# A new order of the filler steps in a decoder layer's scan loop

## The chip, the cores and the metric

The kernel runs on one core of a Trainium2 chip. The metric is the device time of one execution in microseconds. The core has five engines with an instruction queue each: TensorE (PE, with its weight loads shown as PEld), VectorE (DVE), ScalarE (ACT), GpSimd (POOL) and SyncE (SP, which issues the DMAs here). They meet only through semaphores.

## The reference

A decoder layer over 8 batches of 512 tokens with 256 features, in float32. Three sublayers follow each other, each with a residual and a layer norm behind it:

```python
x = _layernorm(x + _L0_attn_ref(x, ...), axis=-1)             # a Mamba block
x = _layernorm(x + _L0_xattn_ref(x, ctx_1024, ...), axis=-1)  # slot attention, 3 rounds of a GRU cell
x = _layernorm(x + _L0_ffn_ref(x, ...), axis=-1)              # squared relu FFN, then 5 spiking steps
```

The Mamba block projects x to u and z, runs a causal convolution of width 4 and a silu over u, and then for each of 512 channels and 16 states the recurrence h[t] = exp(dt[t] * A) * h[t-1] + dt[t] * B[t] * u[t], with y[t] the sum over the states of h[t] * C[t]. y (plus u * D) is gated by silu(z) and projected back. Slot attention repeats three times: a norm of the slots, scores against 64 context rows, a softmax over the slots' axis, a weighted sum, and a GRU cell with reset gate r, update gate z and candidate n. The FFN is 256 to 1024 to 256 with relu squared; five spiking steps then turn y into a count.

## The kernel before

The kernel is a software pipeline over the batches. Iteration i does the Mamba part of batch i, the slot attention of batch i-1, the FFN of batch i-2 and the spike count of batch i-3, and prepares u and the layer norm of batch i+1. Iterations 0 to 2 fill the pipeline one part at a time, iterations 3 to 6 are a hardware loop, iteration 7 is the last with a scan, and a drain with an order of its own follows. At the end of each iteration all engines meet (`meet`).

Inside an iteration the frame is the scan: 4 chunks of 128 channels by 8 pairs of states make 32 groups g. For each group ACT issues the decay (two exponentials, L1175), DVE a multiply (L1435) and a scan over 2 x 512 time steps (L1444), POOL the product with C (L519), and PE, two positions later, sums the states by transposing matmuls (`hsum`, L808) in the bank `py`. When the 8 pairs of a chunk are done, ACT copies the sum (L1195), PE turns it back (`y_back`, L820) and DVE adds u * D (L1477). Three limits tie them: ACT's decay of group g waits for scan g-3, DVE's scan g waits for `hsum` g-4, and POOL's product g for scan g.

All other work is cut into steps and dropped between these frame instructions. `plan` is a table from (engine, position) to a list of steps; position g comes after group g's frame work on that engine, on DVE ("mid", g) comes between scan g and multiply g+1, and (g) after that multiply. `take` issues the steps of a position. Each engine works its own list in order, so a step that waits holds up everything behind it on its engine. A step's name is followed by the attention round (0 to 2) or the FFN half, and a part number:

- slots: `norm` (PE L639, ACT L1073), `score` (DVE L1367), `weigh` (ACT L1079), `soft` (DVE L1373), `colsum` (PE L646), `recol` (DVE L1379), `spread` (PE L651), `renorm` (DVE L1385), `gate_h` (PE L661), `gate_x` (PE L666, ACT L1082), `cand_h` (PE L670), `hold` (DVE L1390), `cand_x` (PE L676), `cand` (ACT L1141, POOL L488 and L491), `final` (PE L703, L707)
- z half of the Mamba projection: `zed` (PE L742, ACT L1130, DVE L1347)
- FFN: `up` (PE L773, ACT L1098 relu and L1100 square), `down` (PE L781, ACT L1103 or DVE L1355). `up`, `down`, `zed` and `y_back` share the one bank `pc`
- next batch: `turn` (PE L567), `u` (PE L575), `conv` (DVE L1313), `silu` (ACT L1012), `outp` (PE L754), `outr` (PE L722), `xp` (PE L581)

`gate_x` and `cand_x` contract 64 rows; part 0 and 1, or 2 and 3, use different halves of the array's rows. The tail of an iteration is the two `y_back` halves (L827), DVE's L1469 and L1473, `outp(3)`, `xp`, the statistics on DVE (L1286) and the norm (L1297).

Of the kernel before, what the change touches and what calls it, by code (L numbers as in the profile page):

```python
# [104 lines left out]
def decoder_layer(nc, bc_dram, x, ctx_in, cols_d, w_inT, w_xT, w_dtT, w_outT, wq_d, wk_d, wv_d, wihT, whhT, w_fcT, w_prT, out):  # L105
    with ExitStack() as ctx:
        def sb(name, shape, dt=F32):
            return ctx.enter_context(nc.sbuf_tensor(name, shape, dt))
# [209 lines left out]
        at("act", ("start", ("ctx", 0)), ("head", ("load",), ("ctx", 1)),
                      (0, ("ctx", 2), ("sq", 0), ("ctx", 3), ("rest",), ("sp_exp",), ("norm", 0), ("x2t", 0)), (1, ("sp_ln",)),
                      (2, ("weigh", 0), ("x2t", 1), ("zed", 0)), (4, ("zed", 1)),  # L320
                      (5, ("gate_x", 0, 0), ("gate_x", 0, 1), ("reset", 0), ("gate_x", 0, 2), ("gate_x", 0, 3)), (6, ("keep", 0)),
                      (7, ("out_norm",), ("zed", 2)), (8, ("cand", 0), ("zed", 3)), (10, ("up", 0, 0), ("sq", 1)), (11, ("norm", 1), ("up", 0, 1)),
                      (12, ("up", 0, 2), ("up", 0, 3)), (13, ("weigh", 1), ("next_norm",)),
                      (15, ("gate_x", 1, 0), ("gate_x", 1, 1), ("reset", 1), ("gate_x", 1, 2)), (16, ("gate_x", 1, 3), ("keep", 1), ("down", 0, 1)),
                      (18, ("down", 0, 3)), (19, ("cand", 1), ("up", 1, 0)), (20, ("turn",), ("sq", 2)), (21, ("up", 1, 1), ("norm", 2), ("up", 1, 2)),
                      (22, ("up", 1, 3)), (23, ("weigh", 2), ("gate_x", 2, 0)), (25, ("gate_x", 2, 1)), (26, ("reset", 2)),
                      (27, ("gate_x", 2, 2), ("gate_x", 2, 3), ("keep_x2",)), (28, ("keep", 2)), (30, ("cand", 2), ("final", 0)),
                      (32, ("u", 0), ("u", 1), ("u", 2)), (33, ("u", 3), ("gate_table",)), (34, ("silu", 0), ("final", 1), ("silu", 1)),
                      ("end", ("silu", 2), ("silu", 3)))
        at("dve", ("start", ("spike", 0), ("ctx", 0), ("spike", 1), ("ctx_norm",)), ("head", ("spike", 2), ("spike", 3), ("spike", 4)),  # L330
                      (("mid", 0), ("spike", 5)), (("mid", 2), ("score", 0)), (("mid", 3), ("soft", 0)), (3, ("soft2", 0), ("recol", 0)),
                      (("mid", 4), ("zed", 0)), (4, ("out_stats",)), (("mid", 5), ("renorm", 0)), (("mid", 6), ("zed", 1)), (6, ("out_shift",)),
                      (7, ("hold", 0)), (("mid", 8), ("zed", 2)), (("mid", 9), ("zed", 3)), (("mid", 12), ("score", 1)), (12, ("next_stats",)),
                      (("mid", 13), ("soft", 1), ("next_shift",)), (13, ("soft2", 1)), (("mid", 14), ("recol", 1)), (14, ("renorm", 1)),
                      (17, ("hold", 1)), (("mid", 22), ("score", 2)), (("mid", 24), ("soft", 2), ("soft2", 2)), (24, ("recol", 2)),
                      (("mid", 25), ("renorm", 2)), (25, ("down", 1, 1)), (("mid", 28), ("hold", 2)), (28, ("down", 1, 3)), (31, ("conv", 0, 0)),
                      (("mid", 32), ("conv", 0, 1), ("conv", 0, 2), ("conv", 2, 0)), (33, ("final", 0), ("final", 1)),
                      ("end", ("conv", 2, 1), ("conv", 2, 2)))
# [1318 lines left out]
```

## Time and profile before

| | us |
|---|---|
| median of 3 runs | 1557.25 |
| lowest, highest | 1556.33, 1557.73 |
| the profiled execution | 1557.25 |
| its span, first to last instruction | 1555.5 |
| mean granted clock of PE | 0.921 of full |

Times in the rows are microseconds from the start of the span. The layer norm that ends an iteration (L1297) starts at 180.62, 352.95, 528.82, 705.17, 881.44, 1058.86, 1236.34 and 1413.93, so an iteration from the third on takes 176 to 178 us; the drain takes the rest. The stretch 1061 to 1238 is iteration 6, called the steady one here. In a row of the time order the first number is the start, the second the busy time, and a bracket gives the idle time of the engine ahead of it and what ended it; the next start tells more of a matmul's cost than its own duration, since matmuls are pipelined.

### The profile page before, as it was taken

What the parts mean: (1) busy time and instruction counts of PE and PEld (TensorE: products, weight loads), DVE (VectorE), ACT (ScalarE), POOL (GpSimd) and SP (SyncE); (2) the same over time, 40 slices, a digit from 0 to 9 for tenths busy, and PEclk for the clock granted to TensorE, in tenths of its full rate; (3) what the DMA queues carried; (4) which work ended last, traced back from release to release, by engine and by line L of the source; (5) the groups of instructions that cost most, each with busy time, mean ns of one, the idle gap of its engine ahead of it and who ended that gap; (6) DMA issues with size and microseconds to landing.
All of it is one profiled execution on the core that took longest, in us unless ns stands there. A gap on an engine that the chain in (4) does not pass through costs nothing. (4 is left out here: it accounts for less than half of the span.)

```text
span 1555.5 us, 16668 instructions
## 1 busy us (share of the span) xinstructions
PE 1332.5 (86%) x5624; PEld 804.0 (52%) x5624; DVE 1289.1 (83%) x1463; ACT 993.6 (64%) x1581; POOL 878.7 (56%) x470
## 2 busy tenths in 40 slices
PE   5565887696999889996999889996999879988996
PEld 3344544463566545663466545664465545555354
DVE  3999689886988899888988899988989789983545
ACT  5543476557776577757776578757777478744732
POOL 0766267754877367753867367763767457760000
PEclk8775899897999899998999899998999989998999
DMA  7633353316332353316332253315323163320000
GB/s 245 234 127 130 102 200 118 113 54 233 122 109 95 119 183 133 120 46 233 121 116 100 81 206 133 123 55 205 135 108 121 45 216 135 114 77 0 7 7 27
DMA packets 64292, 188.50 MB, mean 121 GB/s; under 512 B 6256, under 2 KB 22000, under 8 KB 64240
## 3 DMA queue, kind: packets, MB, share of 16 engines
q1 hardware_dynamic: 64240, 187.84, 34.5%
q8 instruction: 28, 0.46, 0.1%
q14 instruction: 24, 0.20, 0.0%
HBM read 183.10 MB, written 4.72 MB: 121 GB/s over the span
## 5 line engine op out<-in xcount | busy, mean ns | idle before, releaser
L519 POOL TENSOR_TENSOR reg_a<-reg_a,cb 128x1024 f32<-128x1024 f32 (+1 forms) x256 | 611.9, 2396 | 305.5 <-DVE reg_a L1444 305.2
L1444 DVE TENSOR_TENSOR_SCAN reg_a<-reg_a,pb 128x1024 f32<-128x1024 f32 x256 | 584.8, 2284 | 27.7 <-ACT reg_a L1175 12.5
L1175 ACT ACTIVATE reg_a<-dt,neg_a 128x511 f32<-128x511 f32 x512 | 335.4, 710 | 44.0 <-DVE reg_a L1444 43.0
L1435 DVE TENSOR_TENSOR pb<-bb,pb 128x1024 f32<-128x1024 f32 x256 | 314.1, 1227 | 16.4 <-DMA bb<-bc_rows 1.1
L808 PE MATMUL py<-ident,reg_a 128*128 128x128 f32 x1984 | 273.3, 286 | 51.0 <-POOL reg_a L519 50.8
L808 PEld LDWEIGHTS py<-ident,reg_a 128*128 128x128 f32 x1984 | 239.3, 148 | 144.4 <-issue 71.2
L661 PE MATMUL px<-hT,whh 128*128 128x512 f32 x252 | 120.7, 616 | 0.0
L1082 ACT ACTIVATE xs<-px,half_b 128x512 f32<-128x512 f32 x63 | 41.7, 685 | 121.0 <-PE pb L666 87.1
L773 PE MATMUL pc<-x2T,w_fc 128*128 128x512 f32 x192 | 93.7, 611 | 7.6 <-DVE sz L1347 7.1
L781 PE MATMUL pc<-w_pr,reg_m 128*128 128x256 f32 x384 | 89.9, 382 | 3.4 <-ACT reg_m L1100 3.4
L742 PE MATMUL pc<-xnT,w_in 128*128 128x512 f32 x128 | 78.6, 747 | 15.3 <-DVE sz L1347 13.9
L661 PEld LDWEIGHTS px<-hT,whh 128*128 128x128 f32 x252 | 45.4, 194 | 69.0 <-issue 65.7
L781 PEld LDWEIGHTS pc<-w_pr,reg_m 128*128 128x128 f32 x384 | 70.7, 190 | 20.0 <-issue 7.4
L666 PE MATMUL px<-ex,vw 64*128 64x512 f32 x126 | 62.9, 641 | 3.4 <-DVE ex L1385 3.1
L504 POOL TENSOR_TENSOR dt<-dt,reg_y 128x512 f32<-128x512 f32 x32 | 40.7, 1284 | 41.9 <-ACT reg_y L1164 41.9
L754 PE MATMUL pb<-w_out,reg_y 128*128 128x256 f32 x256 | 58.6, 383 | 0.0
L491 POOL TENSOR_TENSOR hT<-xs 128x512 f32<-128x512 f32 x42 | 53.3, 1269 | 3.3
L773 PEld LDWEIGHTS pc<-x2T,w_fc 128*128 128x128 f32 x192 | 32.6, 190 | 40.5 <-issue 29.4
L754 PEld LDWEIGHTS pb<-w_out,reg_y 128*128 128x128 f32 x256 | 48.7, 193 | 9.3 <-issue 3.3
L482 POOL TENSOR_TENSOR xs<-xs,hT 128x1024 f32<-128x1024 f32 x21 | 49.8, 2370 | 6.5 <-ACT xs L1089 6.4
L488 POOL TENSOR_TENSOR xs<-xs,silu 128x512 f32<-128x512 f32 x42 | 53.4, 1272 | 0.0
L1098 ACT ACTIVATE reg_m<-pc 128x512 f32<-128x512 f32 x48 | 28.5, 594 | 35.1 <-PE pc L773 35.0
(277 smaller groups left out, 2306.5 us busy)
## 6 DMA issues: line engine op xcount, KB each, us to landing
bb<-bc_rows SPq DMA_DIRECT2D x256, 512.0 KB, 3.6
cb<-bc_rows SPq DMA_DIRECT2D x64, 512.0 KB, 6.5
xin<-x_in SPq DMA_DIRECT2D x8, 512.0 KB, 3.4
xs<-x_in SPq DMA_DIRECT2D x8, 512.0 KB, 3.3
x_out<-reg_m SPq DMA_DIRECT2D x5, 512.0 KB, 3.0
w_in<-w_inT_in SPq DMA_DIRECT2D x1, 1024.0 KB, 7.3
w_fc<-w_fcT_in SPq DMA_DIRECT2D x1, 1024.0 KB, 10.9
w_pr<-w_prT_in SPq DMA_DIRECT2D x1, 1024.0 KB, 13.2
```

The costliest lines, as they stand in the source:

```text
L488: pool.tensor_tensor(nn[:, at], nn[:, at], one_z[:, at], ALU.mult).then_inc(s["nz_done"], 1)
L519: pool.tensor_tensor(h[:, g % HR, 0:n], h[:, g % HR, 0:n], cb[:, 2 * q:2 * q + n], ALU.mult).then_inc(s["hc_done"], 1)
L661: pe.matmul(gate_bank[j], whh[:, e, j * P:(j + 1) * P], hT[:, e], start=(e == 0), stop=False)
L666: pe.matmul(gate_bank[j], vw[rows, (j // 2) * P:(j // 2 + 1) * P], ex[rows], start=False, stop=True).then_inc(s["x_full"], 1)
L742: mm = pe.matmul(pc[:], w_in[:, e, (DT + c) * P:(DT + c + 1) * P], xnT[:, e], start=(e == 0), stop=(e == ET - 1))
L754: mm = pe.matmul(op_bank(i2), yv[:, c, i2 * P:(i2 + 1) * P], w_out[:, c], start=(c == 0 and i2 % 2 == 0), stop=(c == DT - 1), skip_group_c ...
L773: mm = pe.matmul(unit_bank(half, "up", j, mamba), w_fc[:, e, f * P:(f + 1) * P], x2T[:, e], start=(e == 0), stop=(e == ET - 1))
L781: mm = pe.matmul(bank[:, (i2 % 2) * E:(i2 % 2 + 1) * E], hid[:, j, i2 * P:(i2 + 1) * P], w_pr[:, half * UPS + j], start=(j == 0), stop=(j ...
L808: mm = pe.matmul(py[:, cols_], h[:, g % HR, j, cols_], ident[:], is_transpose=True, start=(q == 0 and j == 0 and i2 == 0), stop=(q == PAIR ...
L1175: ins = act.activation(d_a[:, g % DR, j, 1:], dt[:, c, 1:], ACT.Exp, scale=neg_a[:, c * NS + n + j:c * NS + n + j + 1])
L1435: dve.tensor_tensor(pb[:, 1:3, :], bb[:, g % HB], pb[:, 0:1, :].to_broadcast([P, 2, L]), ALU.mult).then_inc(s["mul_done"], 1)
L1444: dve.tensor_tensor_scan(h2[:, g % HR], d_a2[:, g % DR], pb[:, 1:3, :].rearrange("p a t -> p (a t)"), 0.0, ALU.mult, ALU.add).then_inc(s[" ...
```

## The change

Only the table `plan` changes. No step is added or removed, none changes its instructions, and the waits inside each step stay. The steps of PE, ACT, DVE and POOL get other positions, here two lines of PE's as an example:

```diff
-                      (20, ("turn",), ("up", 1, 1), ("norm", 2), ("gate_h", 2, 0)), (22, ("up", 1, 2)), (23, ("up", 1, 3)),
+                      (20, ("up", 1, 0), ("up", 1, 1), ("turn",)), (21, ("norm", 2), ("gate_h", 2, 0)), (22, ("up", 1, 2)), (23, ("up", 1, 3)),
...
-                      (27, ("cand_h", 2, 0), ("cand_h", 2, 1), ("down", 1, 2)), (28, ("cand_x", 2, 0)), (29, ("cand_x", 2, 1), ("down", 1, 3)),
+                      (27, ("gate_x", 2, 2), ("gate_x", 2, 3), ("cand_h", 2, 0), ("cand_h", 2, 1)), (28, ("cand_x", 2, 0), ("down", 1, 3)),
```

The other moves that matter below: on PE `cand_h(0,1)` goes from position 6 to 7 behind `zed(2)`; the pairs `gate_x(1,2)`, `(1,3)` and `gate_x(2,2)`, `(2,3)`, each split by a position, stand together; `outp(0)` and `outr` go to 32 and `outp(1)` to 33 (before 33, 34 and 34). On ACT `cand(0)` goes behind `zed(3)`, and `gate_x(2,0)` from 23 to 25. On DVE `score(1)` goes from ("mid", 12) to ("mid", 13), `score(2)` from ("mid", 22) to ("mid", 23), `conv(2,1)` and `conv(2,2)` from "end" to ("mid", 33) and ("mid", 34). On POOL `dt` comes earlier and `keep(0)` later, behind the product of group 8. Two lines of the table fall away, so every line of the code behind it has a number lower by 2 in the changed kernel.

PE from the y back of chunk 1 on (positions 18 to 22; L808 is `hsum`, 8 matmuls a group; L773 `up`, L567 `turn`, L639 and L640 `norm(2)`, L661 `gate_h(2,0)`), before:

```order
L808 MATMUL py<-ident,reg_a 128x128 x8
L773 MATMUL pc<-x2T,w_fc 128x512 x2
L808 MATMUL py<-ident,reg_a 128x128 x16
L567 MATMUL px<-ident,st 128x128 x8
L773 MATMUL pc<-x2T,w_fc 128x512 x2
L639 MATMUL px<-hT,gT 64x512
L640 MATMUL px<-xs,ones 64x512
L639 MATMUL px<-hT,gT 64x512
L640 MATMUL px<-xs,ones 64x512
L661 MATMUL px<-hT,whh 128x512 x2
L808 MATMUL py<-ident,reg_a 128x128 x16
L773 MATMUL pc<-x2T,w_fc 128x512 x2
```

and now (each line number is 2 lower):

```order
L806 MATMUL py<-ident,reg_a 128x128 x24
L771 MATMUL pc<-x2T,w_fc 128x512 x4
L565 MATMUL px<-ident,st 128x128 x8
L806 MATMUL py<-ident,reg_a 128x128 x8
L637 MATMUL px<-hT,gT 64x512
L638 MATMUL px<-xs,ones 64x512
L637 MATMUL px<-hT,gT 64x512
L638 MATMUL px<-xs,ones 64x512
L659 MATMUL px<-hT,whh 128x512 x2
L806 MATMUL py<-ident,reg_a 128x128 x8
L771 MATMUL pc<-x2T,w_fc 128x512 x2
```

`up(1,0)` and `(1,1)` now stand together behind three `hsum`, and an `hsum` stands ahead of `norm(2)`.

PE at positions 27 to 29 (L676 is `cand_x`, L781 `down`), before:

```order
L781 MATMUL pc<-w_pr,reg_m 128x256 x4
L808 MATMUL py<-ident,reg_a 128x128 x8
L676 MATMUL pb<-ex,vw 128x512
L808 MATMUL py<-ident,reg_a 128x128 x8
L676 MATMUL px<-ex,vw 128x512
L781 MATMUL pc<-w_pr,reg_m 128x256 x4
```

and now:

```order
L806 MATMUL py<-ident,reg_a 128x128 x8
L674 MATMUL pb<-ex,vw 128x512
L779 MATMUL pc<-w_pr,reg_m 128x256 x4
L806 MATMUL py<-ident,reg_a 128x128 x8
L674 MATMUL px<-ex,vw 128x512
L806 MATMUL py<-ident,reg_a 128x128 x8
```

The last `down` was behind both `cand_x` and is now ahead of the second one and of the `hsum` between them.

PE at the end of iteration 7 (L754 is `outp`, L722 `outr`, L795 the last `hsum`, L827 the y back by halves), before:

```order
L808 MATMUL py<-ident,reg_a 128x128 x16
L795 MATMUL py<-ident,reg_a 128x128 x8
L754 MATMUL pb<-w_out,reg_y 128x256 x4
L827 MATMUL pc<-ident,reg_y 128x128 x2
L827 MATMUL pb<-ident,reg_y 128x128 x2
L722 MATMUL pb<-xs,ident 128x256 x4
L754 MATMUL pb<-w_out,reg_y 128x256 x12
```

and now:

```order
L806 MATMUL py<-ident,reg_a 128x128 x16
L752 MATMUL pb<-w_out,reg_y 128x256 x4
L720 MATMUL pb<-xs,ident 128x256 x4
L793 MATMUL py<-ident,reg_a 128x128 x8
L752 MATMUL pb<-w_out,reg_y 128x256 x4
L825 MATMUL pc<-ident,reg_y 128x128 x2
L825 MATMUL pb<-ident,reg_y 128x128 x2
L752 MATMUL pb<-w_out,reg_y 128x256 x8
```

`outp(0)` and `outr` moved ahead of the last `hsum`, and `outp(1)` ahead of the y back.

## Rows read from the trace of the kernel before

**Rows 1.** Part 1 of the page: busy us, share of the span, instructions.

```profile
PE 1332.5 (86%) x5624; PEld 804.0 (52%) x5624; DVE 1289.1 (83%) x1463; ACT 993.6 (64%) x1581; POOL 878.7 (56%) x470
```

**Rows 2.** Windows: stretch, us, then busy us of PE, PEld, DVE, ACT, POOL; clock.

```profile
1061.00:1238.00 177.00, 160.79 (x694) 96.20 (x694) 156.99 (x175) 124.80 (x200) 113.08 (x59) 0.95 0.37 128
1238.00:1416.00 178.00, 153.04 (x662) 92.64 (x662) 148.07 (x154) 115.70 (x185) 111.94 (x58) 0.93 0.36 125
```

**Rows 3.** DVE's waits in one iteration: line, releaser, total us, times, longest.

```profile
DVE y_sb L1355 <- PE pc L781: 4.8, 1, 4.8
DVE sz L1347 <- ACT sz L1130: 2.0, 2, 1.7
DVE reg_y L1477 <- PE pc L820: 1.7, 1, 1.7
DVE reg_a L1444 <- ACT reg_a L1175: 1.4, 1, 1.4
```

**Rows 4.** DVE in order of time, 1061 to 1240: start, us, line [idle before <-releaser].

```profile
1122.39 1.23 DVE L1435 TENSOR_TENSOR pb<-bb,pb 128x1024 f32<-128x1024 f32 x1
1123.53 0.74 DVE L1477 SCALAR_TENSOR_TENSOR reg_y<-u,cols,pc 128x512 f32<-128x512 f32 x1
...
1149.80 1.23 DVE L1435 TENSOR_TENSOR pb<-bb,pb 128x1024 f32<-128x1024 f32 x1
1151.11 2.29 DVE L1444 TENSOR_TENSOR_SCAN reg_a<-reg_a,pb 128x1024 f32<-128x1024 f32 x1
...
1209.68 0.69 DVE L1355 TENSOR_TENSOR y_sb<-y_sb,pc 128x512 f32<-128x512 f32 x1 [4.84 <-PE pc L781]
...
1236.34 1.90 DVE L1297 TENSOR_SCALAR x<-pb,post_mv,post_rstd 128x256 f32<-128x256 f32 x4 [1.12 <-POOL post_rstd L471]
```

**Rows 5.** PE in order of time, the same iteration.

```profile
1089.01 3.58 PE L742 MATMUL pc<-xnT,w_in 128*128 128x512 f32 x4 [0.27 <-ACT x2T L1152]
...
1094.00 1.98 PE L742 MATMUL pc<-xnT,w_in 128*128 128x512 f32 x4 [0.54 <-DVE sz L1347]
...
1104.61 1.13 PE L666 MATMUL px<-ex,vw 64*128 64x512 f32 x4
...
1148.69 1.12 PE L666 MATMUL px<-ex,vw 64*128 64x512 f32 x2
1149.75 1.09 PE L808 MATMUL py<-ident,reg_a 128*128 128x128 f32 x8
...
1184.40 1.02 PE L646 MATMUL px<-sums,ex 64*128 64x1 f32 x8 [0.30 <-DVE sums L1373]
...
1217.66 3.70 PE L575 MATMUL px<-xnT,w_in 128*128 128x512 f32 x8 [0.30 <-ACT x L1147]
...
1232.96 2.74 PE L581 MATMUL py<-u,w_x 128*128 128x512 f32 x6
```

**Rows 6.** POOL in order of time, the same iteration.

```profile
1168.75 9.32 POOL L519 TENSOR_TENSOR reg_a<-reg_a,cb 128x1024 f32<-128x1024 f32 x4
```

**Rows 7.** ACT in order of time, the same iteration.

```profile
1120.91 0.60 ACT L1098 ACTIVATE reg_m<-pc 128x512 f32<-128x512 f32 x1 [0.64 <-PE pc L773]
```

**Rows 8.** PE in order of time, end of the last scan iteration.

```profile
1399.69 1.97 PE L795 MATMUL py<-ident,reg_a 128*128 128x128 f32 x8 [1.17 <-POOL reg_a L519]
1401.45 2.59 PE L754 MATMUL pb<-w_out,reg_y 128*128 128x256 f32 x8
...
1404.32 1.89 PE L722 MATMUL pb<-xs,ident 128*128 128x256 f32 x8
1406.05 5.34 PE L754 MATMUL pb<-w_out,reg_y 128*128 128x256 f32 x24
```

**Rows 9.** DVE in order of time, the same stretch.

```profile
1410.56 1.63 DVE L1286 BATCH_NORM_STATS2 post_st<-pb 128x6 f32<-128x256 f32 x4 [4.72 <-PE pb L754]
```

**Rows 10.** PE in order of time, second iteration.

```profile
248.59 1.47 PE L808 MATMUL py<-ident,reg_a 128*128 128x128 f32 x8 [2.44 <-POOL reg_a L519]
```

**Rows 11.** DVE in order of time, second iteration.

```profile
312.06 2.29 DVE L1444 TENSOR_TENSOR_SCAN reg_a<-reg_a,pb 128x1024 f32<-128x1024 f32 x1 [2.01 <-ACT reg_a L1175]
```

More of the change, by code:

```diff
@@ L301, in at @@
                 plan[(engine, position)] = steps
-        at("pe", ("start", ("load",)), (1, ("ctx", 1), ("ctx", 2), ("ctx", 3), ("norm", 0), ("gate_h", 0, 0), ("x2t", 0), ("x2t", 1)),
-                      (3, ("colsum", 0), ("zed", 0)), (4, ("zed", 1), ("gate_h", 0, 1), ("spread", 0)),
+        at("pe", ("start", ("load",), ("ctx", 1), ("ctx", 2)), (1, ("ctx", 3), ("norm", 0), ("gate_h", 0, 0), ("x2t", 0), ("x2t", 1)),
+                      (3, ("colsum", 0), ("zed", 0), ("gate_h", 0, 1), ("spread", 0)), (4, ("zed", 1)),
@@ L318, in decoder_layer @@
[L318 to L338, printed above, removed]
@@ L339, in decoder_layer @@
-        at("pool", ("start", ("ctx", 0), ("spike", 0)), (3, ("dt", 1), ("out_stats",)), (6, ("dt", 2), ("dt", 3)), (7, ("keep", 0)), (8, ("cand", 0)),
-                      (12, ("next_stats",)), (17, ("keep", 1)), (18, ("cand", 1)), (27, ("keep", 2)), (28, ("cand", 2)), (34, ("final", 1)))
+                      (14, ("down", 0, 0), ("colsum", 1), ("gate_h", 1, 1)), (15, ("spread", 1), ("down", 0, 1)),
+                      (16, ("gate_x", 1, 0), ("gate_x", 1, 1), ("gate_h", 1, 2), ("gate_h", 1, 3), ("gate_x", 1, 2), ("gate_x", 1, 3), ("cand_h", 1, 0)),
@@ new lines, in decoder_layer @@
+                      (29, ("cand_x", 2, 1)), (30, ("u", 0), ("u", 1), ("final", 0)), (32, ("u", 2), ("u", 3), ("outp", 0), ("outr",)),
+                      (33, ("outp", 1)), (34, ("xp", 0)), ("end", ("outp", 2), ("outp", 3), ("xp", 1), ("xp", 2), ("xp", 3)))
+        at("act", ("start", ("ctx", 0)), ("head", ("load",), ("ctx", 1)), (0, ("ctx", 2), ("sq", 0), ("ctx", 3), ("rest",), ("norm", 0)),
+                      (1, ("sp_exp",), ("x2t", 0), ("sp_ln",)), (2, ("weigh", 0), ("x2t", 1)), (3, ("zed", 0)),
+                      (5, ("zed", 1), ("gate_x", 0, 0), ("gate_x", 0, 1), ("reset", 0), ("gate_x", 0, 2), ("gate_x", 0, 3)), (6, ("keep", 0)),
+                      (7, ("zed", 2)), (8, ("out_norm",), ("zed", 3), ("cand", 0)), (10, ("up", 0, 0), ("sq", 1), ("norm", 1)), (11, ("up", 0, 1)),
+                      (12, ("up", 0, 2), ("up", 0, 3)), (14, ("weigh", 1), ("next_norm",)), (15, ("gate_x", 1, 0), ("down", 0, 1)),
+                      (16, ("gate_x", 1, 1), ("reset", 1), ("gate_x", 1, 2), ("gate_x", 1, 3), ("keep", 1)), (17, ("down", 0, 3)),
+                      (19, ("cand", 1), ("up", 1, 0)), (20, ("sq", 2), ("turn",), ("up", 1, 1)), (21, ("norm", 2)), (22, ("up", 1, 2)),
+                      (23, ("up", 1, 3)), (24, ("weigh", 2)), (25, ("gate_x", 2, 0)), (26, ("keep_x2",), ("gate_x", 2, 1)),
+                      (27, ("reset", 2), ("gate_x", 2, 2), ("gate_x", 2, 3), ("keep", 2)), (30, ("cand", 2), ("u", 0), ("final", 0)),
+                      (31, ("u", 1), ("u", 2)), (32, ("u", 3), ("gate_table",)),
+                      ("end", ("silu", 0), ("silu", 1), ("silu", 2), ("final", 1), ("silu", 3)))
```

22 lines of the change are left out of this document (14 added, 8 removed).

## The prediction

> **What bounds the kernel now.** I read the page's first part, then the windows by iteration, then VectorE's waits inside one iteration, then each engine in order of time. No engine is full over the span: TensorE (PE) 86%, VectorE (DVE) 83% [rows 1]. In one steady iteration of 177 us PE is busy 160.8 us and DVE 157.0 us [rows 2], so each has under 20 us to spare, and a step placed badly on one is paid for by the other. DVE's named waits show where: 4.8 us for PE's second FFN product `down(1, 3)`, 2.0 for the gate `zed`, 1.7 for the transposed y of chunk 1, 1.4 for a decay that ScalarE (ACT) issued late [rows 3]. The rest of DVE's idle time is the step between a multiply and the scan that reads it. So the time goes to DVE's stream of 32 scans an iteration, with PE so close behind that it decides in four places: around positions 18, 25 and 28, and in the tail behind the last scan.
>
> **How the sum is made.** I followed one steady iteration forward, from 1061.7 to DVE's last instruction at 1236.34 + 1.90 = 1238.24 us [rows 4], each instruction at its duration in the trace, in the new order. I note how late (+) or early (-) an engine is against before.
>
> *Start to the first `zed`.* PE issues the same steps in the same order (`ctx` only changes its label). ACT puts `norm(0)` ahead of `sp_exp`, but the set of its work before `weigh(0)` is the same, and so is the time. 0 us. The first `zed` takes 3.58 us on PE instead of 1.98 twice as slow, so at 1.2 and not 2.4 GHz [rows 5]; the change leaves the gap before it.
>
> *Positions 5 to 10.* `gate_h(0,1)` and `spread(0)` now come a position earlier, so PE reaches the gates 1.1 us early. But `cand_h(0,1)` now stands behind a state sum (`hsum`, 0.9) and `zed(2)` (1.8): DVE's `hold(0)` gets its second half 1.1 us late. The 0.3 us wait for `zed(2)` falls away. DVE +0.8. ACT now does the candidate after `zed(3)`, so the relu of `up(0,0)`, before at 1120.91 after 0.64 us of idle time [rows 7], comes some 1.2 us later, and PE, which has one bank for `up` and y back, gets +1.2 and in `up(0,2)` +2.0.
>
> *Positions 14 to 18.* `gate_x(1,2)` and `(1,3)` are next to each other again. Such a pair uses different rows of the array and takes 1.13 us together, a single one 1.12 [rows 5]; joining them gives PE 1.1 us back. DVE waits 0.7 us for `soft(1)` instead of 1.0 us for `renorm(1)`. PE reaches the y back of chunk 1 at +0.65, DVE waits 2.2 us there instead of 1.7 [rows 3]. Both leave position 18 at +0.65.
>
> *Positions 19 to 25.* `up(1,0)` now stands next to `up(1,1)`, which must wait for ACT's relu out of the one bank (0.60 us [rows 7] plus the way: 0.8). Then `hsum` of position 21 stands ahead of `norm(2)`. It needs POOL's product, which comes after POOL's `cand(1)`: four such products run back to back from 1168.75 in 9.32 us [rows 6], 2.33 each; with `cand(1)` 0.7 us later the first ends at 1171.8, PE is there at 1169.8 and idles 2.0 us. Before, `norm(2)` and `gate_h(2,0)` filled this. PE is then about 2.6 us late. DVE's `score(2)` has moved one group back as well, so `colsum(2)`, before at 1184.40 [rows 5], can't start before 1186.5 anyway: PE +2.1, DVE's `renorm(2)` waits 1.2 us. In return `decay` is no longer stuck behind a gate on ACT: the wait of 1.4 us [rows 3] goes. DVE leaves at +0.6.
>
> *Positions 26 to 29.* The second pair of `gate_x` is joined: PE -1.1. DVE waits 0.95 us more in `hold(2)`, where `cand_h(2,1)` is late. Then the largest single term: before, DVE's `down(1,3)` at 1209.68 had waited 4.84 us [rows 4], since PE had an `hsum` (1.0) and the single `cand_x(2,1)` (1.1) ahead of the product. These now follow it; with PE 1.0 us late net, the wait is 1.9 us, 2.9 less. DVE -1.4 at the last scans.
>
> *The pockets.* A multiply and the scan behind it are 1.31 us apart (1149.80 to 1151.11, [rows 4]), while a filler between them starts 1.14 us after the multiply (1122.39 to 1123.53): an edit that takes fillers out of such places costs 0.17 us each. The new table has 11 fillers behind a multiply (before 14) and 16 behind a scan (before 18): 5 x 0.17 = 0.85 us, of which some 0.4 falls where DVE waits anyway; the rest is in the figures above. The Trainium skill, "VectorE: DVE Perf Modes", section "The DRAIN you can't avoid", says that a next operation starts only once the pipe is empty, and that semaphores between chained ones cost nothing extra. By that rule this term is 0 instead of 0.45 us, some 2.5 us less over the run; the trace here disagrees with it, and I keep the rows.
>
> *Tail.* PE's u products for chunks 2 and 3 started at 1217.66 [rows 5]. Now `cand_x(2,1)` is behind `down(1,3)`, so the slots' new state is 1.4 us later, and one `hsum` is ahead: PE's work from there to its last `outp`, 1232.96 - 1217.66 = 15.3 us, starts at 1218.1 and ends at 1233.4. DVE does two convolution steps earlier, so nothing covers its wait for `outp(3)` any more; its last statistics follow PE, and it ends at about 1238.0. An iteration gains 0.2 us: DVE's lead of 1.4 us is lost in the tail, as PE is the later one there.
>
> *The other iterations.* Iteration 0 has only the scan part; its tail is PE's, in the same amount: 0. In iteration 1 PE has no FFN, and the wait of 2.01 us for a decay [rows 11] goes, against 1.1 us more in `hold(0)` and some shorter waits for `renorm`: -1.5. In iteration 7, with 153.0 us of PE work in 178 [rows 2], PE is idle around the last scan and then has `hsum` at 1399.69, the y back, `outr` from 1404.32 to 1406.05 and three `outp` of 1.75 us each until 1411.3 [rows 8], and DVE waits 4.72 us for them [rows 9]. Now `outp(0)`, `outr` and `outp(1)` stand ahead of the y back, the first two in the idle time: the last `outp` ends at 1407.0, 4.2 us earlier, 1.4 of it from the earlier scan. The drain behind it is not touched.
>
> Sum: 5 x (-0.2) - 1.5 - 4.2 = -6.7 us on the span of 1555.5. The profiled execution took 1557.25 us, 1.75 outside its span, and is also the median of the three; so 1550.6, say 1551.
>
> **Bounds of what the trace does not show.** The wait at `hsum` of position 21: 0 if POOL is early, or 2.0 plus a slower clock (below), I take 2.0. The relu wait: 0 to 0.9. `down(1,3)`: between 0 and 4.8, I take 1.9. The tail: from -1.6 (DVE's lead kept) to +1.5 (PE as late as at position 25). For five iterations these make -8 to +7.5 around the forecast.
>
> **Rivals.** A, slower: the new idle 2.0 us on PE at position 21 lets its clock fall. In iteration 1 an idle time of 2.44 us was followed by an `hsum` of 1.47 us instead of 1.09 [rows 5, 10], and the `zed` of 3.58 us follows such gaps too. `hsum`, `norm(2)`, `gate_h(2,0)` and `hsum` there are 5.3 us of work; at half the clock for half of it that is +2.4 us on PE. From about +1 us on it reaches the end, since PE decides at `down(1,3)` and in the tail: in the five steady iterations 5 x 2.4 - 6.7 = +5.3, or 1562.6. Against it: the gap is shorter than 2.44, and PE was full before it.
>
> B, no change: the hand-followed lateness is a little too small (0.8 us more on PE per iteration), and 5 x 0.8 + 2 eats the gain of the last iteration: 1557.
>
> C, more: DVE's lead survives the tail, since ACT and PE are quicker there than I have them: 5 x (-1.4) - 1.5 - 4.2 = -12.7, or 1544.5.
>
> **Chances.** The forecast 0.45 (its own range 1547 to 1554.5), A 0.21, B 0.21, C 0.13. A measurement of this kernel can tell about 0.2%, 3.1 us, from no change. Faster by more: 0.40 + 0.13 + 0.01 = 0.54; within: 0.05 + 0.17 + 0.01 = 0.23; slower: 0.23. The range 1543 to 1564 leaves out the outer third of A, where the slower clock lasts longer, and the part of C below 1543, and what I have not thought of.
>
> **What would show it.** Right: DVE's wait at `down(1,3)` about 2 us, no wait for a decay at position 26, a new wait of about 1 us in each `hold` with k = 0 and 2 and at `renorm(2)`, a wait of PE for POOL of about 2 us behind `turn`, a wait of DVE for `outp` at each iteration's end, and iteration 7 some 4 us shorter. Wrong: the granted clock of a steady iteration under 0.95 or steady iterations over 178 us (A), or steady iterations under 176 us (C).

## The result, and the profile of the changed kernel

The changed kernel is slower: 1583.51 us median of 4 runs (1582.43 to 1583.9) against 1557.4 for the kernel before (4 runs beside them), ratio 1.0168 with a 95% interval of 1.015 to 1.0185. That is 26.1 us more. The forecast was 1551, its range ended at 1564. Both were wrong.

The profiled execution of the changed kernel took 1578.58 us, 5 less than the timed ones (its mean granted clock was 0.921, theirs 0.906 to 0.916). So the traces show 21.3 of the 26.1 us. The page's first part, to be held against [rows 1]:

```profile
span 1576.8 us, 16668 instructions
PE 1320.8 (84%) x5624; PEld 802.8 (51%) x5624; DVE 1320.2 (84%) x1463; ACT 993.4 (63%) x1581; POOL 873.1 (55%) x470
```

PE is busy 12 us less. DVE is busy 31 us more with the same 1463 instructions. A change of order can add waits, but it should not add busy time; an instruction must have become longer. The groups by line (busy us, mean ns, then idle before) say which. First the kernel before, then the changed one:

```profile
L1425 DVE TENSOR_TENSOR pb<-dt,u 128x512 f32<-128x512 f32 x32 | 25.0, 782 | 17.1 <-POOL dt L504 17.1
```

```profile
L1423 DVE TENSOR_TENSOR pb<-dt,u 128x512 f32<-128x512 f32 x32 | 45.5, 1421 | 16.1 <-POOL dt L502 16.1
...
L1301 DVE SCALAR_TENSOR_TENSOR next_sh<-next_mv,next_rstd 128x4 f32<-128x4 f32 x8 | 6.9, 865 | 1.1 <-POOL next_rstd L469 1.1
```

L1423 is `step_input`, the product dt * u at the start of each chunk: 20.5 us of the 31. `next_shift` (L1301, a small step of the next batch's layer norm) adds 5.8: it took 0.13 us before and now 1.10 in iterations 1 to 6. The layer norm that ends an iteration (L1295) starts at 180.65, 361.25, 541.74, 721.93, 902.75, 1082.31, 1262.86 and 1435.69. So iteration 0 is unchanged, iteration 1 is 8.3 us longer, iterations 2 to 6 are 2.1 to 4.6 longer, iteration 7 is 4.8 shorter. Iteration 0 has no slot steps, hence nothing that could stand ahead of a product dt * u.

DVE and GpSimd in order of time in iteration 6 of the changed kernel (start, duration):

```profile
1165.80 1.22 DVE L1433 TENSOR_TENSOR pb<-bb,pb 128x1024 f32<-128x1024 f32 x1
1167.10 2.29 DVE L1442 TENSOR_TENSOR_SCAN reg_a<-reg_a,pb 128x1024 f32<-128x1024 f32 x1
1169.30 0.72 DVE L1383 SCALAR_TENSOR_TENSOR ex<-ex,sums,px 128x512 f32<-128x512 f32 x1
1169.94 2.43 DVE L1423 TENSOR_TENSOR pb<-dt,u 128x512 f32<-128x512 f32 x1
...
1202.11 2.29 DVE L1442 TENSOR_TENSOR_SCAN reg_a<-reg_a,pb 128x1024 f32<-128x1024 f32 x1
1204.32 0.66 DVE L1365 CUSTOM_DVE_ANT_0 st<-px,st 64x512 f32<-64x512 f32 x1
...
1205.09 2.31 DVE L1423 TENSOR_TENSOR pb<-dt,u 128x512 f32<-128x512 f32 x1
...
1165.36 2.37 POOL L517 TENSOR_TENSOR reg_a<-reg_a,cb 128x1024 f32<-128x1024 f32 x1 [2.20 <-DVE reg_a L1442]
1169.46 2.35 POOL L517 TENSOR_TENSOR reg_a<-reg_a,cb 128x1024 f32<-128x1024 f32 x1 [1.74 <-DVE reg_a L1442]
...
1204.48 2.36 POOL L517 TENSOR_TENSOR reg_a<-reg_a,cb 128x1024 f32<-128x1024 f32 x1 [1.33 <-DVE reg_a L1442]
```

Behind scan 15 GpSimd's product with C starts when the scan ends, at 1169.46. `renorm(1)` now stands between the scan and dt * u, so dt * u starts at 1169.94, inside that product, and ends at 1172.37, 0.56 us after the product ended at 1171.81. Behind `score(2)` the same: it ends at 1207.40, GpSimd's at 1206.84, again 0.56. DVE's multiply at 1165.80 runs wholly beside a product of GpSimd in 1.22 us; it reads bb from SBUF and pb from PSUM (the memory that the matmuls write), while dt * u reads two operands from SBUF. In the kernel before the place between scan and dt * u was empty in groups 7, 15 and 23:

```profile
1177.63 2.29 DVE L1444 TENSOR_TENSOR_SCAN reg_a<-reg_a,pb 128x1024 f32<-128x1024 f32 x1
1179.84 0.67 DVE L1425 TENSOR_TENSOR pb<-dt,u 128x512 f32<-128x512 f32 x1
...
1180.00 2.73 POOL L519 TENSOR_TENSOR reg_a<-reg_a,cb 128x1024 f32<-128x1024 f32 x1 [1.93 <-DVE reg_a L1444]
```

There dt * u was in first, and GpSimd paid: 2.73 us instead of 2.36, with 0.51 us of dt * u left when it started. The Trainium skill, "GPSIMD Engine Reference", section "Specifications", states that GpSimd shares its SBUF interfaces with VectorE, and names VectorE instructions with two SBUF inputs as a case of contention. The trace agrees, and shows the price: 0.67 us becomes 2.31 to 2.43.

It stood in the trace of the kernel before too, in a view that the prediction did not read: the shortest, median and longest of one line.

```profile
L1425 DVE TENSOR_TENSOR pb<-dt,u x32: 672/680/1442, 34.1 to 1357.3; 128x512 f32<-128x512 f32 x32
...
L1303 DVE SCALAR_TENSOR_TENSOR x_sh<-x_mv,x_rstd x7: 162/163/165, 345.6 to 1401.6; 128x4 f32<-128x4 f32 x7
L1303 DVE SCALAR_TENSOR_TENSOR out_sh<-out_mv,out_rstd x5: 820/822/825, 573.9 to 1282.5; 128x4 f32<-128x4 f32 x5
```

The same instruction on four elements took 0.16 us in one place and 0.82 in another: `x_sh` where GpSimd is idle, `out_sh` while it works.

Not only instructions with two SBUF operands grow. `next_var` reads one small tile in SBUF and writes another; it took 0.17 us in the kernel before and 0.48 here, ending at 1152.68, when two products of GpSimd (1147.96 to 1152.66) were done:

```profile
1152.20 0.48 DVE L1289 TENSOR_SCALAR next_var<-next_mv 128x4 f32<-128x4 f32 x1
...
1147.96 4.70 POOL L517 TENSOR_TENSOR reg_a<-reg_a,cb 128x1024 f32<-128x1024 f32 x2
```

No run tested this form by itself.

DVE's waits in iteration 6 of the changed kernel (total us, times, longest), for [rows 3]:

```profile
DVE y_sb L1353 <- PE pc L779: 2.1, 1, 2.1
DVE px L1388 <- PE px L668: 2.0, 2, 1.2
...
DVE ex L1383 <- PE px L649: 1.3, 1, 1.3
...
DVE post_st L1284 <- PE pb L752: 0.9, 1, 0.9
DVE reg_y L1475 <- PE pc L818: 0.7, 1, 0.7
```

Most waits are where they were forecast and as long: 2.1 for `down(1,3)` (forecast 1.9), no decay, 1.2 and 0.9 in the two `hold` (1.1 and 0.95), 1.3 in `renorm(2)` (1.2), a wait of 0.9 at the iteration's end. The wait for the y back is 0.7 instead of 2.2. In this iteration the waits were foreseen and the time was lost beside them.

### The profile page after: what moved, and what is told of

The parts are those of the page before. It is cut to its first block and busy times, and to the rows that moved or that the text cites. A ratio compares the mean times of both kernels' runs of the same rounds, so it can differ in the third digit from the quotient of the medians.

```text
span 1576.8 us, 16668 instructions
## 1 busy us (share of the span) xinstructions
PE 1320.8 (84%) x5624; PEld 802.8 (51%) x5624; DVE 1320.2 (84%) x1463; ACT 993.4 (63%) x1581; POOL 873.1 (55%) x470
## 5 line engine op out<-in xcount | busy, mean ns | idle before, releaser
L517 POOL TENSOR_TENSOR reg_a<-reg_a,cb 128x1024 f32<-128x1024 f32 (+1 forms) x256 | 605.2, 2373 | 308.6 <-DVE reg_a L1442 308.4
L806 PE MATMUL py<-ident,reg_a 128*128 128x128 f32 x1984 | 278.7, 290 | 65.9 <-POOL reg_a L517 65.2
L806 PEld LDWEIGHTS py<-ident,reg_a 128*128 128x128 f32 x1984 | 244.7, 150 | 148.9 <-POOL reg_a L517 81.4
L1423 DVE TENSOR_TENSOR pb<-dt,u 128x512 f32<-128x512 f32 x32 | 45.5, 1421 | 16.1 <-POOL dt L502 16.1
L1128 ACT ACTIVATE sz<-pc 128x512 f32<-128x512 f32 x32 | 19.0, 593 | 62.3 <-PE pc L740 62.3
L469 POOL TENSOR_TENSOR x_rstd<-x_var,mhalf 128x4 f32<-128x4 f32 x8 | 8.5, 1064 | 82.0 <-DVE x_var L1289 82.0
```

The source lines that it names most:

```text
L517: pool.tensor_tensor(h[:, g % HR, 0:n], h[:, g % HR, 0:n], cb[:, 2 * q:2 * q + n], ALU.mult).then_inc(s["hc_done"], 1)
L806: mm = pe.matmul(py[:, cols_], h[:, g % HR, j, cols_], ident[:], is_transpose=True, start=(q == 0 and j == 0 and i2 == 0), stop=(q == PAIR ...
```

## The experiments

Each was timed beside the kernel before; that one's medians were 1556.9, 1558.4, 1557.2 and 1557.3 in the four groups. A name beginning with a_ is built on the changed kernel, with b_ on the kernel before.

### First group: the clash or the lateness

**a_input_first.** The product dt * u goes ahead of the fillers of its place.

```diff
-                    filler(("mid", g))
-                    if mamba:
-                        if g < GROUPS - PAIRS and g % PAIRS == PAIRS - 1:
-                            step_input(g // PAIRS + 1)
+                    if mamba and g < GROUPS - PAIRS and g % PAIRS == PAIRS - 1:
+                        step_input(g // PAIRS + 1)
+                    filler(("mid", g))
+                    if mamba:
```

> The changed kernel; in each of groups 7, 15 and 23 DVE issues the product dt * u of the next chunk (L1423) straight behind the scan, ahead of the fillers of that place and no longer behind them. Nothing else moves. Theory P (port): that product reads two operands from SBUF and cannot run beside GpSimd's product with C, which starts when the scan ends; straight behind the scan it gets in first. Expected: L1423 back from 2.43 and 2.31 us to 0.67 in all 32 instances, its busy time from 45.5 to about 25 us, the time 1.7 + 1.6 us shorter in seven iterations, 23 us less, of which PE's lateness may take back a few: 1559 to 1564. Theory L (lateness): the loss is that renorm(1) and score(2) stand a group or half a group later and PE and ACT start behind them later. They come another 0.6 us later here, so 1583 or up to 1588.

Measured: 1559.83 us (ratio to before 1.0019, 1.0009 to 1.0028), 23.7 less than the changed kernel; between the two traces it is 16.8. The stretched products of the changed kernel's trace are gone, 23.6 us of DVE. The changed kernel's timed executions had the lower clock (0.906 to 0.916 against 0.922 to 0.926), so part of the 23.7 may lie there; no run separates it. The group by line, and then DVE and GpSimd in order of time behind scan 15:

```profile
L1423 DVE TENSOR_TENSOR pb<-dt,u 128x512 f32<-128x512 f32 x32 | 21.9, 684 | 16.5 <-POOL dt L502 16.5
```

```profile
1151.26 2.29 DVE L1442 TENSOR_TENSOR_SCAN reg_a<-reg_a,pb 128x1024 f32<-128x1024 f32 x1
1153.46 0.67 DVE L1423 TENSOR_TENSOR pb<-dt,u 128x512 f32<-128x512 f32 x1
1154.05 0.74 DVE L1383 SCALAR_TENSOR_TENSOR ex<-ex,sums,px 128x512 f32<-128x512 f32 x1
...
1153.62 2.72 POOL L517 TENSOR_TENSOR reg_a<-reg_a,cb 128x1024 f32<-128x1024 f32 x1 [1.74 <-DVE reg_a L1442]
```

The time is as theory P had it; the steps for PE and ACT came later still, and it was faster.

**b_both_mid, b_both_later, b_renorm_mid.** In the kernel before, renorm(1) and score(2) both between scan and dt * u; both behind the multiply; renorm(1) alone between.

```diff
# b_both_mid; b_renorm_mid has only the first line of it
-(14, ("renorm", 1)), ... (("mid", 22), ("score", 2))
+(("mid", 15), ("renorm", 1)), ... (("mid", 23), ("score", 2))
# b_both_later
+(15, ("renorm", 1)), ... (23, ("score", 2))
```

> The kernel before, with two steps of DVE moved as the change moves them: renorm(1) from behind multiply 15 to between scan 15 and the product dt * u, score(2) from between scan 22 and multiply 23 to between scan 23 and the product dt * u. PE, ACT and POOL keep the old tables. P: two of the four products dt * u take 2.3 to 2.4 us instead of 0.67, DVE busy up by some 23 us, the time 1575 to 1581. L: only what waits for the two steps comes later (PE's gate_x(1) by 2 us, colsum(2) by 3.7 us); DVE's busy time stays at 1289 us, and the time is 1560 to 1580, coming out of longer waits.

> As the run with both steps moved in the kernel before, but each is put behind the multiply that follows (positions 15 and 23), so still later by 1.9 us, and nothing stands between scan 15 or 23 and the product dt * u. P: the product is at 0.67 us everywhere, DVE busy 1289 us, and the time 1557 to 1563, since only waits for the later steps are added. L: at least what the run with both steps between scan and product shows, as they come later still.

> The kernel before with renorm(1) alone moved to between scan 15 and the product dt * u; score(2) stays. P: one product an iteration at 2.4 us, 7 x 1.75 = 12 us more: 1567 to 1571, and DVE's busy time up by 12 us. L: gate_x(1) of PE starts 2 us later, where DVE then waits for hold(1) or not at all: 1557 to 1562, busy time unchanged.

Measured: 1584.54 (1.0171, 1.0154 to 1.0188), 1587.88 (1.0194, 1.0177 to 1.0211) and 1561.37 (1.003, 1.0018 to 1.0041). The busy time went as the port theory had it: L1425 at 48.7, 25.0 and 37.2 us. The times did not: b_both_mid lies above both of its ranges, and the other two are where the theory of the lateness had them. With both steps behind the multiply there is no stretched product at all, and the kernel is still 31 us slower. And 12 us of stretched products cost only 4.5 us with renorm(1) alone; presumably DVE can be late there and wait less for PE afterwards. So in that table the lateness alone can cost all of it, and what the clash adds there cannot be read from these three. b_both_later shows what it turns into; PE in order of time behind the late renorm(1):

```profile
988.27 1.22 PE L666 MATMUL px<-ex,vw 64*128 64x512 f32 x1 [2.41 <-DVE ex L1385]
...
989.28 1.06 PE L666 MATMUL px<-ex,vw 64*128 64x512 f32 x1
...
990.27 5.90 PE L661 MATMUL px<-hT,whh 128*128 128x512 f32 x8
```

PE idles 2.41 us for renorm(1), and the work behind it runs at the lower of its two levels: a gate matmul takes 1.06 us instead of 0.59, `gate_h` 5.90 instead of 3.70 for eight. DVE's first `hold(1)` then waits 5.9 us, where it had waited for nothing. PE is busy 1351.8 us in this run instead of 1332.5. This is the mechanism of rival A, in a place where the prediction did not look for it.

### Second group: two operands, and the smaller clash

**a_psum_input.** The changed kernel with its order; only the second operand differs, for chunks 1 to 3. The values computed are no longer the layer's, so the run serves for its time alone.

```diff
-dve.tensor_tensor(pb[:, 0, :], dt[:, c], u2[:, c], ALU.mult)
+dve.tensor_tensor(pb[:, 0, :], dt[:, c], pb[:, 1, :] if c else u2[:, c], ALU.mult)
```

> The changed kernel with its order, but the product dt * u of chunks 1 to 3 reads pb[:, 1, :] (PSUM, what the last multiply left there) in place of u, so it has one operand from SBUF and one from PSUM; the values of h and y are no longer those of the layer. Port theory as sharpened: the clash is of two SBUF operands with GpSimd's product, so this form is not stretched even behind the fillers: 0.7 us in all places, and the time that of the run with the product ahead of the fillers, 1557 to 1562. Rival W: it is the place behind renorm(1) and score(2) that costs (DVE's own pipe, the semaphore that GpSimd holds), whatever the operands: L1423 stays at 2.3 to 2.4 us there and the time at 1583.

Measured: 1560.07 us (1.002, 1.0007 to 1.0034), as expected. DVE behind renorm(1), and GpSimd at that time:

```profile
1151.86 0.72 DVE L1383 SCALAR_TENSOR_TENSOR ex<-ex,sums,px 128x512 f32<-128x512 f32 x1
1152.50 0.69 DVE L1423 TENSOR_TENSOR pb<-dt,pb 128x512 f32<-128x512 f32 x1
...
1152.02 2.36 POOL L517 TENSOR_TENSOR reg_a<-reg_a,cb 128x1024 f32<-128x1024 f32 x1 [1.74 <-DVE reg_a L1442]
```

Same place, same shape, GpSimd in the midst of its product, and 0.69 us. All 24 products of this form take 0.67 to 0.69 us. It is the second operand from SBUF, not the place. This settles the clash.

**a_first_shift.** As a_input_first, and next_shift in a better place.

```diff
-(("mid", 12), ("next_shift",)), (("mid", 13), ("score", 1)),
+(("mid", 13), ("next_shift",), ("score", 1)),
```

> The changed kernel with the product dt * u ahead of the fillers, and next_shift moved from behind scan 12 to straight behind scan 13, ahead of score(1). Port theory: next_shift took 1.10 us since GpSimd was in a product that had begun 1.3 us before scan 12 ended; at scan 13 GpSimd has caught up and starts its product only when the scan ends. So 0.13 us again, 1 us less in seven iterations: 7 us less than the run without this move, 1551 to 1554. If PE takes over the bound it is less: 1555 to 1558.

**a_steps_early.** The changed kernel's frame; next_shift as above, renorm(1) at 14 and score(2) at ("mid", 22).

> The changed kernel's tables of PE, ACT and POOL; DVE's with renorm(1) back behind multiply 15, score(2) back behind scan 22, next_shift straight behind scan 13. The frame is as it was. No product dt * u has a filler ahead of it, so the port costs nothing, and the steps are ready for PE earlier than in the run with the product ahead of the fillers. Port theory alone: as the run with next_shift moved, 1551 to 1554. If the later score(2) cost something besides, through PE's colsum(2) and renorm(2) (waits of 1.8 us for PE in DVE there), up to 1.8 us an iteration less: 1540 to 1550.

Measured: 1563.19 us (1.0037, 1.0024 to 1.0049) and 1567.11 (1.0057, 1.004 to 1.0074). Both expectations missed. next_shift is at 0.14 us again in both, and DVE's busy time is down by 4 to 5 us, but the time is not. Iterations 2 to 6 take 888.1 us in a_first_shift and 888.9 in a_input_first: the 1 us became wait. a_steps_early lost 3.7 us more in iteration 1 (178.45 against 174.77): score(2), placed earlier, waits 2.4 us for ACT there. Iteration 7 holds no next_shift in either of a_input_first and a_first_shift, has the same instructions in the same order, and took 173.28 us in the first and 177.45 in the second. PE behind `turn` in a_input_first:

```profile
1357.07 1.09 PE L806 MATMUL py<-ident,reg_a 128*128 128x128 f32 x8 [2.70 <-POOL reg_a L517]
...
1358.57 0.59 PE L637 MATMUL px<-hT,gT 128*64 128x512 f32 x1
```

and in a_first_shift:

```profile
1356.10 1.67 PE L806 MATMUL py<-ident,reg_a 128*128 128x128 f32 x8 [2.71 <-POOL reg_a L517]
...
1358.61 1.06 PE L637 MATMUL px<-hT,gT 128*64 128x512 f32 x1
```

An idle time of 2.70 us left the clock up, one of 2.71 was followed by the lower level. Together with two such places earlier in the iteration this is the 4.2 us.

**b_tail.** The kernel before, with the changed order of PE's tail.

```diff
-(33, ("outp", 0)), (34, ("outr",), ("xp", 0), ("outp", 1), ("outp", 2), ("outp", 3), ("xp", 1), ...)
+(32, ("outp", 0), ("outr",)), (33, ("outp", 1)), (34, ("xp", 0)), ("end", ("outp", 2), ("outp", 3), ("xp", 1), ...)
```

> The kernel before with one part of the change on PE: outp(0) and outr from 33 and 34 to 32, outp(1) from 34 to 33, outp(2), outp(3), xp(1) to xp(3) to the end. Of the prediction this is the term of iteration 7: 2.8 of its 4.2 us (the rest was the earlier scan): expected iteration 7 at 174.8 us instead of 177.6, the steady ones within 0.5 of before, the time 1552 to 1556. If PE's tail is the bound in the steady iterations as well, they gain too.

Measured: 1574.46 us (1.0107, 1.009 to 1.0124), some 20 more than expected. Iteration 7 took 174.81 us, as expected; iterations 2 to 6 took 178.6 to 180.4. ACT's waits in one of them:

```profile
ACT reg_y L1191 <- PE py L795: 6.1, 1, 6.1
```

PE now comes to the last hsum later, ACT copies it at position 33, and `u(3)` is queued behind that copy. The changed kernel has `u(3)` of ACT at 32. A step moved on one engine without its partner on another is no test of that step.

### Third group: what was good in the change

**a_norm_back.** As a_first_shift, with norm(2) and gate_h(2,0) of PE ahead of the hsum that waits for GpSimd.

```diff
-(20, ("up", 1, 0), ("up", 1, 1), ("turn",)), (21, ("norm", 2), ("gate_h", 2, 0)),
+(20, ("up", 1, 0), ("up", 1, 1), ("turn",), ("norm", 2), ("gate_h", 2, 0)),
```

> As the run with the product dt * u first and next_shift moved (1563.2 us, steady iterations of 177.45 us), with one more edit: PE's norm(2) and gate_h(2,0) go back from position 21 to 20, ahead of the hsum that waits for GpSimd. In that run PE idled 2.70 us at this hsum in iteration 7, and norm(2) behind it ran at 1.06 to 1.12 us a pair instead of 0.59 (rival A of the prediction). Theory C (clock): without the idle time PE's clock does not fall there; colsum(2) comes 1.6 us earlier, renorm(2)'s wait of 1.81 us in DVE shrinks, and iterations come to 175.5 to 176.5: 1551 to 1557 in all. Theory M (the order of PE as such is the bound, the clock only noise): PE's work is the same and the wait turns up elsewhere; within 2 us of 1563.

Measured: 1563.07 us, the same as without; this trace is of the slowest of its nine executions, 1568.1. The number is theory M's, but the run did not remove the idle time: PE waits 1.6 us ahead of norm(2) instead of 1.8 ahead of hsum. The code lets norm(2) start only when ACT has copied what `turn` wrote; in iteration 5 these copies ended at 1004.61 and norm(2) began at 1004.72. In the changed table ACT makes them behind `sq(2)`, before ahead of it. So theory C was not tested; moving norm(2) on PE alone gives nothing.

**b_down.** Only down(1,3) of PE and gate_x(2,0) of ACT.

```diff
-(28, ("cand_x", 2, 0)), (29, ("cand_x", 2, 1), ("down", 1, 3)),
+(28, ("cand_x", 2, 0), ("down", 1, 3)), (29, ("cand_x", 2, 1)),
-(23, ("weigh", 2), ("gate_x", 2, 0)), (25, ("gate_x", 2, 1)),
+(23, ("weigh", 2)), (25, ("gate_x", 2, 0), ("gate_x", 2, 1)),
```

> The kernel before with the largest single term of the prediction alone: PE's down(1,3) at position 28, ahead of cand_x(2,1) and of an hsum, and ACT's gate_x(2,0) at 25 instead of 23, so that the decay is not stuck behind it. Of the prediction: DVE's wait for down(1,3) from 4.84 to some 2.8 us and the wait of 1.4 us for a decay gone. If DVE sets the time, 3.4 us less in each of six iterations: 1537 to 1545. If the tail is PE's, as the prediction had it, hardly any of it stays: 1553 to 1560; DVE then shows a new wait at the iteration's end.

**b_parts.** The same, and the tail with `u(3)` and `gate_table` of ACT at 32.

> As the run before with down(1,3) and gate_x(2,0) moved, and also the tail: PE's outp(0) and outr at 32, outp(1) at 33, and with them ACT's u(3) at 32 ahead of the copies of the sum (in the run with the tail on PE alone ACT waited 6.08 us for the last hsum with u(3) queued behind it, and DVE 2.66 us for it in the steady iterations). No port clash (all three places ahead of a product dt * u stay empty). Expected: iteration 7 at 171.5 to 174, the steady ones 174 to 176.5: 1538 to 1553, faster than before.

Measured: 1550.82 us (0.9952, 0.9936 to 0.9969) and 1549.3 (0.9952, 0.9935 to 0.9969). Both beat the kernel before; b_down fell between its two ranges, b_parts into its own. In b_down the wait for down(1,3) is 2.9 us instead of 4.8 and the decay's is gone, 3.3 us of DVE, but iterations 2 to 6 became only 0.7 us shorter on the mean: 1.2 us more wait for the y back and a new wait of 1.3 for ACT's copy of u took most of it. That DVE's lead behind position 28 would be lost was forecast. Half of the gain, 3.4 us, is iteration 7 (174.18 instead of 177.59).

### Fourth group: what was left

Open was why the repaired kernel gave 1560 to 1563 and not 1551.

**a_hold.** As a_first_shift, with cand_h(0,1) of PE back ahead of zed(2).

```diff
-(6, ("cand_h", 0, 0)), (7, ("zed", 2), ("cand_h", 0, 1), ...
+(6, ("cand_h", 0, 0), ("cand_h", 0, 1)), (7, ("zed", 2), ...
```

> As the run with the product dt * u first and next_shift moved (1563.2 us; iteration 1 of 174.8, the steady ones 177.5 to 177.9), with PE's cand_h(0,1) back at position 6, ahead of zed(2). There DVE waited 2.85 us for its second half in hold(0) in iteration 1 and 0.85 in the steady ones. If DVE's wait is the loss: iteration 1 at 172, the steady ones 0.8 less: 1553 to 1556. If the second wait only passes to the next place where DVE meets PE (y back, 2.26 us): 1560 to 1563.

**a_hold_mid.** As a_hold, with PE's up(1,0) at 18 and norm(2), gate_h(2,0) at 20, as in the kernel before.

> As the run before with cand_h(0,1) back, and PE's up(1,0) back to 18 and norm(2), gate_h(2,0) back to 20, the order of before at these positions. PE then does not stand still for 1.8 us behind turn, and colsum(2) comes earlier; DVE's wait of 1.81 us at renorm(2) falls below 1. If these waits add up in DVE: 1547 to 1552, since the later parts (down(1,3) early, no late decay, the tail) are the changed kernel's. If not: 1555 to 1561.

Measured: 1553.93 us (0.9979, 0.997 to 0.9989) and 1554.08 (0.998, 0.997 to 0.999). One matmul group moved by one place gave 9.3 us. In the traces it is 3.4 in iteration 1 (174.8 to 171.4), 4.1 in iterations 2 and 3, nothing in 4 to 6, and 2.5 in iteration 7, the one that differed by 4.2 above without an edit of its own. The order behind `turn` gave nothing, and as in a_norm_back the idle time stayed: 2.2 us ahead of norm(2). The wait at renorm(2), expected below 1, is 2.5 us. From iteration 3 on the clock fell there, here in iteration 5:

```profile
993.03 0.94 PE L637 MATMUL px<-hT,gT 128*64 128x512 f32 x1 [2.22 <-issue]
...
993.76 1.06 PE L637 MATMUL px<-hT,gT 128*64 128x512 f32 x1
```

**b_join.** As b_parts, with gate_x(1,2) next to (1,3), and gate_x(2,2) next to (2,3).

```diff
-("gate_x", 1, 2)), (16, ("gate_x", 1, 3), ("cand_h", 1, 0), ...
+("gate_x", 1, 2), ("gate_x", 1, 3)), (16, ("cand_h", 1, 0), ...
-("gate_h", 2, 3), ("gate_x", 2, 2)), (26, ("gate_x", 2, 3)),
+("gate_h", 2, 3)), (26, ("gate_x", 2, 2), ("gate_x", 2, 3)),
```

> As the run of before with down(1,3), gate_x(2,0) and the tail moved (1549.3 us), and both split pairs of gate_x joined: (1,2) with (1,3) at position 15, (2,2) with (2,3) at 26. The prediction gave each joined pair 1.1 us of PE. If PE sets the time of these iterations: up to 2 us an iteration less, 1535 to 1545; if DVE does, or if the pair now delays an hsum: 1547 to 1552. PE's busy time falls by 2 us an iteration either way, 14 in all.

Measured: 1534.21 us (0.9851, 0.9834 to 0.9867), 15.1 less than b_parts, just below its range, and the fastest of all. PE at a joined pair:

```profile
962.00 1.13 PE L666 MATMUL px<-ex,vw 64*128 64x512 f32 x4
963.05 1.09 PE L808 MATMUL py<-ident,reg_a 128*128 128x128 f32 x8
```

Four matmuls in 1.13 us, where the kernel before has two in 1.12, an hsum, and two more in 1.12 [rows 5]. PE's busy time is 1312.9 us against 1327.5 in b_parts: 14.6 us less, and the time went down by the same.

## Why the prediction was wrong, step by step

The step that failed is the one that the whole sum stood on: "each instruction at its duration in the trace, in the new order". The duration of dt * u belonged to its place straight behind the scan. The prediction counted `score(2)` as "moved one group back" and asked what waits for it; it did not ask what now stands behind it on DVE, and what GpSimd does then. The move of `renorm(1)` from behind multiply 15 to behind scan 15, which stretches the other product, is not among the moves it priced. Putting dt * u first gave 23.7 us (a_input_first), 16.8 of it in the traces. `next_shift`, 1.10 us instead of 0.13, is the same step; taking it away gave no time.

- *Positions 5 to 10*: hold(0) 1.2 us in iteration 6, forecast 1.1. In iteration 1 the wait was 2.85 us, 1.75 more than forecast; the matmuls ahead of it run at the full level there (`cand_h` 1.88 us for four), so the clock at this place is not the reason, and which one it is was not looked for. Undoing the move gave 9.3 us (a_hold), and nothing in iterations 4 to 6.
- *Positions 14 to 18*: the y back's wait was forecast at 2.2 us and was 0.7, since dt * u had made DVE late; it was 2.26 in a_first_shift. Joining the pair gives PE what was forecast.
- *Positions 19 to 25*: PE idled 1.8 us behind `turn` (2.0), renorm(2) waited 1.3 (1.2), the decay's wait went. Right in iterations 2 to 6. What the idle time costs is not shown: a_norm_back and a_hold_mid only moved it ahead of norm(2).
- *Positions 26 to 29*: down(1,3) 2.1 us (1.9). Right.
- *The pockets*: 0.17 us each was too small to be seen beside the rest; no run tested it, so neither the row nor the rule of the Trainium skill ("VectorE: DVE Perf Modes", section "The DRAIN you can't avoid") that was weighed there is decided.
- *Tail*: a wait of DVE for PE at each iteration's end, as forecast. Iteration 7 is 4.8 us shorter (4.2), with two stretched products in it. The order of PE is as forecast, but that the number is so near is in part luck: with the same tail the repaired kernels took from 173.3 to 177.5 us there. PE in the changed kernel, for [rows 8]:

```profile
1423.03 1.89 PE L752 MATMUL pb<-w_out,reg_y 128*128 128x256 f32 x8
1424.76 1.89 PE L720 MATMUL pb<-xs,ident 128*128 128x256 f32 x8
1426.49 1.04 PE L793 MATMUL py<-ident,reg_a 128*128 128x128 f32 x8
1427.36 1.89 PE L752 MATMUL pb<-w_out,reg_y 128*128 128x256 f32 x8
...
1429.53 3.62 PE L752 MATMUL pb<-w_out,reg_y 128*128 128x256 f32 x16
```

- *Iteration 1*: forecast 1.5 us shorter, was 8.3 longer. DVE's busy time there rose by 4.8 us; the rest is waits, 2.85 in hold(0) and 4.59 in renorm(2) instead of 2.23. With the product first and hold(0) restored (a_hold) it was 0.9 us shorter than before.
- *Rivals*: The sign set for A, steady iterations over 178 us, came (180.5), but so it does with any loss. A was placed behind `turn`. There the clock stayed up in iterations 2 to 6, and the granted clock of iteration 6 was 0.95 as before. Iteration 6:

```profile
1196.22 1.09 PE L806 MATMUL py<-ident,reg_a 128*128 128x128 f32 x8 [1.77 <-POOL reg_a L517]
1197.25 0.64 PE L637 MATMUL px<-hT,gT 128*64 128x512 f32 x1
```

In iteration 1 it did happen, at this very place:

```profile
293.70 1.92 PE L806 MATMUL py<-ident,reg_a 128*128 128x128 f32 x8 [4.67 <-POOL reg_a L517]
295.55 1.12 PE L637 MATMUL px<-hT,gT 128*64 128x512 f32 x1
```

In the kernel before, behind an idle time of 3.07 us, the first two of the four pairs of `norm(2)` ran at the full level there (0.59 to 0.64) and the other two, after 0.92 us more, at the lower (1.06 to 1.12). So A is at most a part of iteration 1's loss: a_hold has 5.04 us of idle time and the same slow matmuls there, and its iteration 1 is still 0.9 us shorter than before. It is not what made iterations 2 to 6 of the trace longer. A's mechanism was also seen in b_both_later and a_first_shift, and whether it makes the timed executions 5 us longer than the traced one is open. No rival lets an instruction of DVE grow, so the range did not cover it either.

With the clash gone, next_shift moved and hold(0) restored the changed table gives 1553.93 us, within the forecast's own range (1547 to 1554.5). That is no proof of the sum, since two terms of it were out of proportion: the gain of an earlier down(1,3), of the decay and of the tail is 8 us (b_parts), and that of the two joined pairs, which the prediction let vanish in the waits, is 15 (b_join). The changed table has the pairs joined and does not show this gain; on what it spends it was not found.

Left open: in iterations 4 to 6 every kernel with the changed table of PE, or nearly so, and no stretched product took 177.4 to 177.6 us, mostly 177.45 to 177.48, whatever DVE's table; only a_norm_back took 178.0, 177.6 and 179.5. Iterations 5 and 6 of the kernel before are 177.42 and 177.48. b_join shows that it is no bound of the chip (174.1 to 174.6). What fixes this value was not found. Left open too is why the timed executions of the changed kernel are 5 us longer than the profiled one; a lower mean clock goes with it.

## What to carry to other kernels

Before moving an instruction, look at the spread of its line, not only at its mean or median: a line with 0.67 and 1.44 us hints at a neighbour that it collides with, and moving anything ahead of it can turn the good case into the bad one. Put a DVE instruction with two SBUF operands ahead of the event that starts GpSimd, or give it one operand from PSUM, and let others fill the time beside GpSimd's product. And take a large reordering apart: joining two pairs of matmuls that use different rows of the array gave 15 us, more than all the rest, and one group of matmuls in another place made 9 us. When a run is to test an idle time, look whether the idle time is gone in its trace.

## What the runs showed of the hardware

- DVE with two SBUF operands and GpSimd's products did not run beside each other. Whoever came second was longer: DVE's 0.67 us became 2.31 to 2.43, ending 0.56 us after GpSimd's product; GpSimd's 2.36 became 2.72 to 2.73 when DVE was first. The profile counts the wait as busy time.
- Small ones are hit as well: a DVE instruction on 128 x 4 elements took 1.10 us instead of 0.13, and one with a single SBUF operand 0.48 instead of 0.17.
- With one operand in PSUM DVE was not stretched: 0.69 us (a_psum_input), 1.22 us for the multiply.
- The length of the last idle time did not decide PE's clock: after 3.07 us the next four matmuls ran at the full one (kernel before, iteration 1), after 2.22 the lower one (a_hold_mid), and after 2.70 and 2.71 once the full one and once the lower one, in the same instructions; iteration 7 differed by 4.2 us between two kernels that have it word for word the same.
